# Row buffers, the write of the empty slots and the weight split of an expert layer

### Which function is being tuned?

```python
def _L1_ffn_ref(x, W_gate, W_in, b_in, W_out, b_out):
    gate_logits = jnp.einsum('bpd,de->bpe', x, W_gate)
    top_w, top_idx = jax.lax.top_k(gate_logits, K)           # K = 2 of E = 8
    top_w = jax.nn.softmax(top_w, axis=-1)
    combine = jnp.einsum('bpke,bpk->bpe', jax.nn.one_hot(top_idx, E, dtype=x.dtype), top_w)
    out = jnp.zeros_like(x)
    for e in range(E):
        h = jax.nn.gelu(jnp.einsum('bpd,dm->bpm', x, W_in[e]) + b_in[e], approximate=False)
        y = jnp.einsum('bpm,md->bpd', h, W_out[e]) + b_out[e]
        out = out + combine[..., e, None] * y
    return out
...
xn = _layernorm(x, axis=-1)
x = x + _L1_attn_ref(xn, ...) + _L1_ffn_ref(xn, ...)
```

### Which lines change?

Rows of tiles go through six buffers instead of four; the two new ones lie in the staging buffers of the raw weights, which are free by then. The empty slots, a DRAM-to-DRAM copy, are written at the start of the layers phase and no longer at the start of the experts phase. All eight experts' weights are split before the scatter, through four staging buffers that borrow the tiles of the hidden values, and each is saved in two DMAs.

```diff
+            sp.dma_start(xs, slots).then_inc(rows_empty, 16)        # layers phase, behind the load of RAW
             sp.wait_ge(v2_zero, 1)
...
+            sp.wait_ge(rows_empty, 16)                              # end of the layers phase
             sp.wait_ge(raw_in, (DEPTH + 1) * 16)
...
+NXT = 6
+NSTAGE = 4
...
-        WR = [sb(f"w_raw{k}", [P, EHALF]) for k in range(2)]
...
-        XT = [sb(f"tile_rows{k}", [P, NT, ROWW]) for k in range(4)]
+        XT = [sb(f"tile_rows{k}", [P, NT, ROWW])[:] for k in range(4)]
...
+        WR = [sb(f"w_raw{k}", [P, EHALF])[:] for k in range(2)] + [H[:, k:k + 2, :].rearrange("p m x -> p (m x)") for k in (0, 2)]
+        XT += [WR[k][:, 0:NT * ROWW].rearrange("p (c d) -> p c d", c=NT) for k in range(2)]
...
+        def staged(h, e):
+            k = e % NSTAGE
+            return h[:, k // 2, 2 * (k % 2):2 * (k % 2) + 2, :]
...
-            sp.dma_start(xs, slots).then_inc(filled, 16)
-            for e in range(2):
-                sp.dma_start(WR[e][:], expert_w[e]).then_inc(w_in[e], 16)
+            for e in range(NSTAGE):
+                sp.dma_start(WR[e], expert_w[e]).then_inc(w_in[e], 16)
             for e in range(E_):
+                b = e % NSTAGE
                 sp.wait_ge(w_high, e + 1)
+                sp.dma_start(halves(split[e])[:, :, 0:HM * P], staged(HHI, e).bitcast(F32)).then_inc(w_saved[b], 16)
                 sp.wait_ge(w_low, e + 1)
-                sp.dma_start(split[e], WB[e % 2][:].rearrange("p s x -> p (s x)").bitcast(F32)).then_inc(w_saved[e % 2], 16)
-                if e + 2 < E_:
-                    sp.dma_start(WR[e % 2][:], expert_w[e + 2]).then_inc(w_in[e % 2], 16)
+                sp.dma_start(halves(split[e])[:, :, HM * P:EHALF], staged(HLO, e).bitcast(F32)).then_inc(w_saved[b], 16)
+                if e + NSTAGE < E_:
+                    sp.dma_start(WR[b], expert_w[e + NSTAGE]).then_inc(w_in[b], 16)
...
             def load_rows(t):
-                if t >= 4:
-                    sp.wait_ge(y_saved[t % 2], 16 * NT * ((t - 4) // 2 + 1))
+                if t >= NXT:
+                    sp.wait_ge(y_saved[t % 2], 16 * NT * ((t - NXT) // 2 + 1))
...
             for i in range(NBLK):                                   # ScalarE, centering
...
-                if i >= 6:
-                    weights_high(i - 6)
+                if i >= 4:
+                    weights_high(i - 4)
             for n in range(NBLK + 2):                               # ScalarE, rows and gates
...
+                    if i < 4:
+                        weights_high(i + 4)
...
-                    if n + 2 < E_:                                  # ScalarE, attention
-                        weights_high(n + 2)
...
-            for e in range(2):                                      # GpSimd
+            for e in range(E_):
                 weights_low(e)
-            pool.wait_ge(filled, 16)
...
-                if k % 8 == 4 and k // 8 + 2 < E_:                  # GpSimd, between the scatters
-                    weights_low(k // 8 + 2)
```

More of the change, by code:

```diff
@@ L65, in __init__, with layers_phase @@
         self.n, self.live = self.m.n * 4 + self.k, self.m.live
-def layers_phase(nc, layer_qk, layer_w, consts, XF, RAW, raw_in, x_attn):
+def layers_phase(nc, layer_qk, layer_w, consts, XF, RAW, raw_in, x_attn, slots, xs):
     ctx = ExitStack()
@@ L115, in layers_phase @@
         W1B = (PJ[1][:, 0:512], PJ[1][:, 512:1024], X[:])
-        const_in, wo_in, w_in = (sem(x) for x in ("const_in", "wo_in", "w_in"))
+        const_in, wo_in, w_in, rows_empty = (sem(x) for x in ("const_in", "wo_in", "w_in", "rows_empty"))
         v2_zero, prepared = sem("v2_zero"), sem("prepared")
@@ L1632, with experts_phase @@
 NEWTON = 12
-def experts_phase(nc, x_attn, expert_w, expert_b, slots, XF, RAW, out):
+def experts_phase(nc, x_attn, expert_w, expert_b, xs, XF, RAW, out):
     ctx = ExitStack()
@@ L1695, in experts_phase @@
         HB, YB, XP, YT = (BK[0], BK[1], BK[6], BK[7]), BK[2:4], BK[4], BK[5]
-        xs = nc.dram_tensor("expert_rows", (NSLOT, ROWW), F32, kind="Internal").ap()
         split = nc.dram_tensor("expert_w_split", (E_, P, 2 * EHALF), F32, kind="Internal").ap()
@@ L1700, in experts_phase @@
         ytok = yout[0:TOPK * B * N, :].rearrange("(p r) d -> p (r d)", p=P)
-        filled, xa_in = sem("rows_filled"), [sem(f"xa_in{k}") for k in range(2)]
-        w_in, w_saved = [sem(f"w_in{k}") for k in range(2)], [sem(f"w_saved{k}") for k in range(2)]
+        xa_in = [sem(f"xa_in{k}") for k in range(2)]
+        w_in, w_saved = [sem(f"w_in{k}") for k in range(NSTAGE)], [sem(f"w_saved{k}") for k in range(NSTAGE)]
         setup, fold_mm, w_high, w_low = (sem(x) for x in ("setup", "fold_mm", "w_high", "w_low"))
@@ L1739, in _ @@
             sp.dma_start(XN[:, 4:NBLK, :], x_attn[:, 4:NBLK, :]).then_inc(xa_in[1], 16)
-            sp.dma_start(xs, slots).then_inc(filled, 16)
-            for e in range(2):
-                sp.dma_start(WR[e][:], expert_w[e]).then_inc(w_in[e], 16)
+            for e in range(NSTAGE):
+                sp.dma_start(WR[e], expert_w[e]).then_inc(w_in[e], 16)
             for e in range(E_):
+                b = e % NSTAGE
                 sp.wait_ge(w_high, e + 1)
+                sp.dma_start(halves(split[e])[:, :, 0:HM * P], staged(HHI, e).bitcast(F32)).then_inc(w_saved[b], 16)
                 sp.wait_ge(w_low, e + 1)
-                sp.dma_start(split[e], WB[e % 2][:].rearrange("p s x -> p (s x)").bitcast(F32)).then_inc(w_saved[e % 2], 16)
-                if e + 2 < E_:
-                    sp.dma_start(WR[e % 2][:], expert_w[e + 2]).then_inc(w_in[e % 2], 16)
-            for k in range(2):
-                sp.wait_ge(w_saved[k], 16 * E_ // 2)
+                sp.dma_start(halves(split[e])[:, :, HM * P:EHALF], staged(HLO, e).bitcast(F32)).then_inc(w_saved[b], 16)
+                if e + NSTAGE < E_:
+                    sp.dma_start(WR[b], expert_w[e + NSTAGE]).then_inc(w_in[b], 16)
+            for k in range(NSTAGE):
+                sp.wait_ge(w_saved[k], 32 * E_ // NSTAGE)
             sp.wait_ge(expert_ids, 1)
             def load_rows(t):
-                if t >= 4:
-                    sp.wait_ge(y_saved[t % 2], 16 * NT * ((t - 4) // 2 + 1))
+                if t >= NXT:
+                    sp.wait_ge(y_saved[t % 2], 16 * NT * ((t - NXT) // 2 + 1))
                 if t >= 2:
                     sp.wait_ge(x_hi, t - 1)
-                sp.dma_start(XT[t % 4][:].rearrange("p c d -> p (c d)"),
+                sp.dma_start(XT[t % NXT].rearrange("p c d -> p (c d)"),
                              xs[t * BLK:(t + 1) * BLK, :].rearrange("(p c) d -> p (c d)", c=NT)).then_inc(xt_in[t % 2], 16)
@@ L1806, in _ @@
                 mm(G[i % 2][:], CENT[:], XF2(XF, i), start=True, stop=True).then_inc(centered, 1)
-                if i > 0:
+                if i == 0:
+                    mm(ZT[1][:, 0:P], W[:, C_WD:C_WD + P], CENT[:], start=True, stop=True).then_inc(fold_mm, 1)
+                else:
                     variance(i - 1)
-            mm(ZT[1][:, 0:P], W[:, C_WD:C_WD + P], CENT[:], start=True, stop=True).then_inc(fold_mm, 1)
             variance(NBLK - 1)
@@ L1939, in rows_in @@
                 for c in range(NT):
-                    last = flip(XP[:, chunk(c)], XT[t % 4][:, c, 0:P], IDENT[:])
+                    last = flip(XP[:, chunk(c)], XT[t % NXT][:, c, 0:P], IDENT[:])
                 last.then_inc(xp_mm, 1)
@@ L1991, in weights_high @@
             def weights_high(e):
[L1992 to L1995, removed]
+                b = e % NSTAGE
+                act.wait_ge(w_in[b], 16 * (e // NSTAGE + 1))
+                after(act, w_saved[b], 32 * (e // NSTAGE))
+                a(staged(HHI, e), halves(WR[b]), ACT.Copy).then_inc(w_high, 1)
             for i in range(NBLK):
@@ L2071, in weights_low @@
             def weights_low(e):
-                b = e % 2
                 pool.wait_ge(w_high, e + 1)
-                after(pool, w_saved[b], 16 * (e // 2))
-                nc.gpsimd.tensor_tensor(WB[b][:, :, HM * P:2 * HM * P], halves(WR[b][:]),
-                                        WB[b][:, :, 0:HM * P].bitcast(F32), ALU.subtract).then_inc(w_low, 1)
-            for e in range(2):
+                after(pool, w_saved[e % NSTAGE], 32 * (e // NSTAGE))
+                nc.gpsimd.tensor_tensor(staged(HLO, e), halves(WR[e % NSTAGE]), staged(HHI, e).bitcast(F32), ALU.subtract).then_inc(w_low, 1)
+            for e in range(E_):
                 weights_low(e)
-            pool.wait_ge(filled, 16)
             pool.wait_ge(payload, 1)
@@ L2094, in _ @@
                     nc.gpsimd.indirect_dma_start(
-                        out=yout, out_offset=bass.IndirectOffsetOnAxis(ap=XT[t % 4][:, c, P:P + 1].bitcast(U32), axis=0),
+                        out=yout, out_offset=bass.IndirectOffsetOnAxis(ap=XT[t % NXT][:, c, P:P + 1].bitcast(U32), axis=0),
```

(7 more changed lines are left out.)

### What does the profiler show before the change?

One profiled execution on the slowest core, in us unless ns is written; L12 is line 12 of the kernel. 1 busy time (PEld: TensorE's weight loads), 2 busy tenths in 40 slices (PEclk: granted clock), 3 DMA queues, 4 the chain that ended last, 5 costly groups with the idle time before them and its releaser, 6 DMA issues. The chain is left out here.

```text
span 4550.3 us, 113563 instructions
## 1 busy us (share of the span) xinstructions
PE 3993.0 (88%) x42857; PEld 3183.9 (70%) x42857; DVE 3522.0 (77%) x6042; ACT 3106.3 (68%) x4915; POOL 1999.9 (44%) x1148
## 2 busy tenths in 40 slices
PE   6888599999999999999999999999999998763333
PEld 3443378888888888888888878888888886652322
DVE  7888688888888888888888888888888886552223
ACT  5888477877777877777877777787787775332222
POOL 0000355555555555555555555555555552341112
PEclk9999899999999999999999999999999999676666
DMA  2111122323332333232332223232232231432223
GB/s 81 43 43 43 47 67 69 70 65 87 71 68 69 70 83 73 64 71 69 80 77 66 65 68 90 69 70 64 67 94 64 68 72 43 151 120 70 70 70 116
DMA packets 362632, 330.60 MB, mean 73 GB/s; under 512 B 237968, under 2 KB 242448, under 8 KB 359376
## 3 DMA queue, kind: packets, MB, share of 16 engines
q1 hardware_dynamic: 357072, 312.74, 27.6%
q0 software_dynamic: 4992, 10.30, 0.7%
HBM read 69.33 MB, written 29.00 MB: 22 GB/s over the span
## 5 line engine op out<-in xcount | busy, mean ns | idle before, releaser
L703 POOL TENSOR_TENSOR qk_rotated<-qk_rotated,rotary_sines 128x1024 f32<-128x1024 f32 x384 | 924.1, 2406 | 1411.6 <-DVE rotary_sines L784 1411.6
L714 POOL TENSOR_TENSOR qk_rotated<-qk_rotated,rnorm 128x1024 f32<-128x1024 f32 x384 | 733.1, 1910 | 10.1 <-POOL qk_rotated L703 1.6
L792 DVE TENSOR_REDUCE qk_sumsq<-qk_squared 128x16 f32<-128x1024 f32 x384 | 465.7, 1213 | 98.0 <-ACT qk_squared L526 98.0
L233 PE MATMUL ps_proj<-qkv_w_hi,x_shifted_hi 128*128 128x512 f32 x1152 | 510.7, 443 | 16.1 <-DVE rotary_sines L784 11.3
L533 ACT ACTIVATE q_t<-ps_qk_t 128x512 f32<-128x512 f32 x384 | 229.8, 598 | 399.5 <-PE ps_qk_t L289 390.1
L774 DVE TENSOR_TENSOR qk_rotated<-ps_proj,rotary_scaled 128x1024 f32<-128x1024 f32 x384 | 467.6, 1218 | 7.9 <-ACT qk_squared L526 7.6
L784 DVE TENSOR_TENSOR rotary_sines<-ps_proj,rotary_scaled 128x1024 f32<-128x1024 f32 x384 | 467.0, 1216 | 1.7 <-POOL qk_rotated L703 1.7
L235 PE MATMUL ps_proj<-qkv_w_hi,x_shifted_lo 128*128 128x512 f32 x1152 | 459.3, 399 | 0.0
L547 ACT ACTIVATE k_t_by_head<-ps_qk_t 64x512 f32<-64x512 f32 x768 | 451.1, 587 | 10.8 <-PE ps_qk_t L298 1.4
L234 PE MATMUL ps_proj<-qkv_w_lo,x_shifted_hi 128*128 128x512 f32 x1152 | 455.3, 395 | 0.0
L314 PE MATMUL ps_scores<-k_t_by_head,q_t 128*32 128x128 f32 x12288 | 415.1, 276 | 9.3 <-ACT ps_scores L556 4.9
(11 more groups left out here) (303 smaller groups left out, 9651.7 us busy)
## 6 DMA issues: line engine op xcount, KB each, us to landing
v_by_window<-v_tokens SPq DMA_DIRECT2D x1152, 128.0 KB, 2.4
v_by_window<-v_tokens SPq DMA_DIRECT2D x384, 64.0 KB, 2.1
k_t_by_head<-k_t_by_head SPq DMA_DIRECT2D x96, 256.0 KB, 4.3
e_w_split<-expert_w_split SPq DMA_DIRECT2D x46, 512.0 KB, 4.4
v_by_window<-v_by_window SPq DMA_DIRECT2D x192, 64.0 KB, 2.0
qkv_w_raw<-in_layer_qk_dram SPq DMA_DIRECT2D x7, 1664.0 KB, 8.8
expert_w_split<-e_w_split SPq DMA_DIRECT2D x8, 1024.0 KB, 4.9
expert_rows<-in_slots_dram SPq DMA_DIRECT2D x1, 5980.0 KB, 26.6
```

The lines of the kernel that those rows point to most:

```text
L233: mm(out, hi, HI[:, o:o + 512], start=True, stop=False)
L703: tt(u, u, TB[:], ALU.add).then_inc(added, 1)
L714: tt(u, u, r.unsqueeze(3).broadcast_to((P, 2, 8, DH)), ALU.mult).then_inc(scaled, 1)
L792: nc.vector.reduce_sum(SS[:, 16 * i:16 * i + 16], SQ[:].rearrange("p (h e) -> p h e", e=DH), AX).then_inc(sumsq, 1)
```

### How long did it take before?

| | before |
|---|---|
| median of 3 runs | 4553.39 us (4552.75 to 4557.12) |
| profiled execution, own time | 4552.12 us |
| profiled execution, span | 4550.3 us |
| busy over the span | TensorE 88%, VectorE 77%, ScalarE 68%, GpSimd 44% |
| mean granted TensorE clock | 0.939 |
| experts phase, from its first load to the end | 3871 to 4550 us |
| tile loop, from its first matmul | 4054.6 us on |

### What was expected?

The prediction took no engine as the limit on the expert tiles, but SyncE's in-order queue, where weights wait behind the scatter. Savings 281 + 10 - 6 = 285 us gave 4268 us, range 4240 to 4320.

### Faster or slower?

Faster: a run takes 5.8% less time than it did.

| | before | after |
|---|---|---|
| median | 4555.26 us (4552.75 to 4560.56, 4 runs) | 4290.37 us (4285.07 to 4291.35, 4 runs) |
| profiled execution, span | 4550.3 us | 4289.0 us |
| ratio after to before | | 0.9415, interval 0.9398 to 0.9431 |
| from the first matmul of the tile loop to the end (trace) | 495.7 us | 243.0 us |
| mean granted TensorE clock | 0.939 | 0.963 |

The kernel is faster by 264.9 us, 5.9%; the forecast was 285 us. In the traces 252.7 us come from the tile loop and what follows it, 8.6 us from what stands ahead: the loop's first matmul starts at 4046.03 us and no longer at 4054.60.

What follows compares the result with a forecast made beforehand.

Steps and rivals of the forecast that it cites:

- The passes stop for the scatter: Expert tile loop: SyncE's row load waits for tile t-3's scatter, holding back weights; 375.1 us in 19 times, passes 22.7 us.
- The wait goes: Expert tile loop with six buffers: scatter wait gone, a pass takes 7.8 us; eighteen passes save 268 us, first held one 13.
- If TensorE stays at its lower clock between shorter passes: Expert tile loop, alternative case: a pass takes 10 us and the kernel about 4310 us; no chance of its own given.
- The attention stage loses ScalarE's waits and copies: Attention stage ahead of the tile loop: ScalarE's raw-weight waits, 7.1 us, and the copies go; 10 us saved.
- The sorting gains four copies: Sorting loop before the attention stage: it gains four copies, 4 us lost.
- the slot write costs 2 us: Start of the layers: the 26.6 us write of empty slots moves ahead of the first value copies; 2 us lost.
- The way to slower: Tile loop and first batch: remaining SyncE waits hold every pass, slot write delays 26.6 us; 4570 us; chance of slower 0.03.

### Why the forecast had the cause right and one size too small

The main cause of the measured outcome is that the scatter's wait left SyncE's queue. Six row buffers alone, in the kernel before, gave 4295.2 us and 257.9 us of the 264.9; the whole change with four buffers gave 4545.88 us, 7.3 us. With four buffers in the changed kernel SyncE waits 374.9 us in 19 times, each time ahead of a load of weights, for a tile's scatter that comes at the end of a pass (TensorE's work on one tile); with six it waits 4.4 us.

The chain of the kernel before shows one such wait, and the timeline of SyncE the same loads:

```profile
4286.76 2.24 DMA expert_y<-e_q,e_tile_rows
4290.62 3.94 DMA e_w_split<-expert_w_split
4294.60 0.80 PE e_ps L1951
```
```profile
4289.02 0.33 SPq L1759 DMA_DIRECT2D e_tile_rows<-expert_rows  x1
4290.10 0.33 SPq L1767 DMA_DIRECT2D e_bias<-in_expert_b_dram  x1
4290.62 0.33 SPq L1768 DMA_DIRECT2D e_w_split<-expert_w_split  x1
```

The scatter ends at 4289.00, the row load is issued at 4289.02, and the load of the weights' first half follows 1.6 us later.

The Trainium skill says in "DMA: Bandwidth & Descriptors", Anatomy of one DMA — SWDGE (gpsimd) path, a section on DMAs that GpSimd issues, that DMA engines do not wait on semaphores and that such a wait happens on the issuing sequencer. The traces agree for SyncE's loads too: in the kernel before the load of the weights' first half, for which SyncE's waits from 4000 to 4550 us show none of its own, was issued only when the row load ahead of it had got its scatter, and TensorE stood for 13.96 us. In "Perfetto Trace Analysis", Optimization Strategy, the same skill says that a gap which repeats on an engine can mean too little SBUF for the next tile, the number of buffers being one case. Here it was: two more buffers cut 13.96 us ahead of each tile to 2.7 to 4.5 us ahead of every second one. The buffers that were short were those of the rows, though TensorE waited for weights.

Point by point:

- *The passes stop for the scatter, which the row load of the next-but-one tile waits for.* Right, by the two runs named above, six buffers alone and the whole change with four.
- *The wait goes, and what is left is the load of the weights' first half, issued some 4 us after the end of the pass two before and landing in some 4 us.* The mechanism was right. Its size is where the forecast failed: 7.8 us for a pass, 9.24 us measured. Eighteen passes are 18 x 1.44 = 26 us of shortfall. The timeline of the changed kernel has the steps, one pair of passes:

```profile
4113.64 0.80 PE L1961 MATMUL e_ps<-e_tile_x_hi,e_w_split 128*128 128x512 f32 x1 [4.54 <-DMA e_w_split<-expert_w_split]
...
4122.38 0.40 PE L1961 MATMUL e_ps<-e_tile_x_hi,e_w_split 128*128 128x512 f32 x1
...
4124.34 0.74 DVE L2297 TENSOR_SCALAR e_tile_y<-e_ps,e_bias 128x512 f32<-128x512 f32 x1
...
4125.24 0.33 SPq L1780 DMA_DIRECT2D e_w_split<-expert_w_split  x1
...
4125.68 0.37 SPq L1768 DMA_DIRECT2D e_w_raw<-expert_rows  x1
...
4126.80 0.33 SPq L1776 DMA_DIRECT2D e_bias<-in_expert_b_dram  x1
...
4127.32 0.33 SPq L1777 DMA_DIRECT2D e_w_split<-expert_w_split  x1
...
4132.03 0.74 PE L1961 MATMUL e_ps<-e_tile_x_hi,e_w_split 128*128 128x512 f32 x1 [3.08 <-DMA e_w_split<-expert_w_split]
```

The first of two passes ends at 4122.38. The load of the first half (line 1777) is issued 4.9 us later, behind VectorE's output of a tile (which itself stands behind other work of VectorE), the load of the second half, the rows and the bias, and TensorE starts 4.7 us after that: this second pass takes 9.65 us in place of 8. And the first pass, with matmuls of 0.63 us in its first half and 0.39 us behind, took 8.74 us in place of the 6.41 us of a pass that was not held. Two passes are 8.74 + 9.65 = 18.4 us.

- *If TensorE stays at its lower clock between shorter passes, a pass takes 10 us.* Half right. After a stop of 4.54 us the first matmul takes 0.80 us and the next tile's, in the pass that follows without a stop, 0.40 us; the mean granted clock in the loop is 0.89. With the first half of the weights moved ahead in SyncE's queue, same loads and bytes, no tile's first matmul in the loop waits for that half, where it was 35.9 us in 12 times, the granted clock is 1.00 and a pass takes 6.99 us; the kernel took 4248.31 us, 42 us less than the changed one. So the stop and the lower clock went together once the order in the queue was another. "TensorE: Matmul & The Clock Gate" in the Trainium skill has the default as the lower of two levels, 1.2 and 2.4 GHz, that activity lifts. The matmuls of 0.80 and 0.40 us, a factor of two, agree.
- *The attention stage loses ScalarE's waits and copies, 10 us.* From the last step of the sorting to the first matmul of the loop it was 110.5 us and is 99.6 us: 11 us in these two traces. The waits for raw weights are gone from ScalarE's list in that stretch; no run separates them from the copies, and the kernel with six buffers alone, which has the old code there, took 107.5 us.
- *The sorting gains four copies, 4 us lost; the slot write costs 2 us at the start of the layers.* The experts phase begins 0.9 us later, and the sorting ends 2.4 us later, so the sorting lost 1.5 us. The 0.9 us shows no cost of the slot write: in four traces with that write moved the phase began anywhere from 3870.9 to 3874.8 us, and at 3871.4 us before.
- *The way to slower: SyncE's remaining waits hold every pass as long as the scatter did.* They do add up, 130.2 us in 21 times, but mostly under the passes: what shows at TensorE are stops of 2.7 to 4.5 us, for the first half of the weights, which is issued behind them.

In the traces the gain is 261.3 us, 23.7 us under the forecast of 285: the tile loop and what follows brought 252.7 us in place of 281, and the stages ahead of it 8.6 us in place of 4. By the medians the result, 4290.37 us, is 22 us above the forecast and within its range.

How much depth is needed was tested as well: with five buffers the kernel took 4339.85 us, 81% of the gain. TensorE then stops only ahead of every second tile, but for 7.3 to 10.2 us.

### What carries over to other kernels?

A buffer count is best judged by what stands behind its wait in an in-order queue: here a row buffer that was needed late held back weights that were needed at once. When a buffer's wait is taken away, follow the queue to the wait that is next, count every issue ahead of the urgent load, and price the pass at the clock that the trace shows after a stop of that length; then put the load with the least slack first.

### What did the runs show of the hardware?

With TensorE stopped for 2.7 to 4.5 us ahead of every second tile, the mean granted clock of the changed kernel's loop was 0.89; with these stops gone, by another order of SyncE's loads, it was 1.00 over 140 us. The busy time of TensorE for 638 records in each of the two stretches fell from 147.48 to 132.53 us.

From issue to landing, the 512 KB halves of the weights took a median of 4.6 us in the kernel before (4111 to 4180 us), 4.7 us in the changed kernel and 4.7 us with the reordered queue, while the mean traffic of these stretches was 68, 176 and 219 GB/s. The means hide bursts: in single slices of 1.7 us the kernel before also reached 297 GB/s, so the load times are not shown to be free of the traffic. Two other transfers did take longer: the row loads of 260 KB went from 2.6 to 4.5 and 5.5 us, and the four indirect scatters of a tile from 2.2 us to some 4.5 us in the changed kernel and 3.9 us with the reordered queue.
